# Second layer's heads: score products and value products of neighbouring groups alternate

## What was changed

The function with the four score products and the one with the twelve value products are each cut into four pieces. In the turn of group g they are issued alternately: one score product of g, then three heads of the value products of g - 1. The waits keep their conditions but stand with the piece that opens them: the wait for `combine(g - 2)` and for the scaled values stands now after the first score product and not after the fourth. The output step that stood between scores and values moves behind both. Shapes, banks and counts of instructions are the same.

```diff
--- before.py
+++ after.py
@@ -1077,24 +1077,28 @@
                                                QK[:, g, i * HALF:(i + 1) * HALF], ident[0:GW, 0:GW])
                 last.then_inc(l1_T, 1)
 
-            def head_A(g):
-                pe.wait_ge(l1_Tc, (HH + 1) * (g + 1))
-                for half, c0, c1, b, at in SCORES:
-                    if g and at == 0:
-                        pe.wait_ge(l1_Am, 3 * (g - 1) + b - 2)
-                    last = nc.tensor.matmul(bank[b][0:GW, at * GW:(at + c1 - c0) * GW], kT1[g % 2][:, half, :],
-                                            qT1[g % 2][:, half, c0:c1, :].rearrange("p c q -> p (c q)"),
-                                            start=True, stop=True)
-                    if (at + c1 - c0) == 4:
-                        last.then_inc(l1_A, 1)
-
-            def head_O(g):
-                pe.wait_ge(l1_vw, g // 2 + 1)
-                if g:
-                    pe.wait_ge(l1_ow, 2 * g)
-                else:
-                    pe.wait_ge(l1_read, CHAIN_AT[-1])
-                for h in range(HEADS):
+            def head_scores(g, piece):
+
+                half, c0, c1, b, at = SCORES[piece]
+                if piece == 0:
+                    pe.wait_ge(l1_Tc, (HH + 1) * (g + 1))
+                if g and at == 0:
+                    pe.wait_ge(l1_Am, 3 * (g - 1) + b - 2)
+                last = nc.tensor.matmul(bank[b][0:GW, at * GW:(at + c1 - c0) * GW], kT1[g % 2][:, half, :],
+                                        qT1[g % 2][:, half, c0:c1, :].rearrange("p c q -> p (c q)"),
+                                        start=True, stop=True)
+                if (at + c1 - c0) == 4:
+                    last.then_inc(l1_A, 1)
+
+            def head_values(g, quarter):
+
+                if quarter == 0:
+                    pe.wait_ge(l1_vw, g // 2 + 1)
+                    if g:
+                        pe.wait_ge(l1_ow, 2 * g)
+                    else:
+                        pe.wait_ge(l1_read, CHAIN_AT[-1])
+                for h in range(3 * quarter, 3 * quarter + 3):
                     if h % 4 == 0:
                         pe.wait_ge(l1_Am, 3 * g + h // 4 + 1)
                     last = nc.tensor.matmul(
@@ -1134,16 +1138,16 @@
                     head_T(g + 1)
                 for i in outs[0:1]:
                     head_out(i)
-                head_A(g)
-                for i in outs[1:2]:
-                    head_out(i)
-                if g:
-                    head_O(g - 1)
-                for i in outs[2:3]:
+                for piece in range(4):
+                    head_scores(g, piece)
+                    if g:
+                        head_values(g - 1, piece)
+                for i in outs[1:3]:
                     head_out(i)
                 for i in CHAIN_IN[g] if g < len(CHAIN_IN) else ():
                     chain(i)
-            head_O(GROUPS - 1)
+            for quarter in range(4):
+                head_values(GROUPS - 1, quarter)
             transposes(3, 0)
             head_out(7)
             pe.wait_ge(l1_Oc, GROUPS)
```

## The program it belongs to

```python
kv = einsum('blhd,blhe->blhde', k, v)
F_t = cumsum(exp_s[..., None] * kv, axis=1)
G_t = cumsum(s_i[..., None] * kv, axis=1)
H_t = cumsum(kv, axis=1)
M = alpha[..., None] * F_t + beta[..., None] * G_t + gamma[..., None] * H_t
out = einsum('blhd,blhde->blhe', q, M)
mu = mean(out, axis=-1, keepdims=True)
var = mean(square(out - mu), axis=-1, keepdims=True)
out = ((out - mu) / sqrt(var + 1e-05)).reshape(B, L, D) @ Wo.T
```

## Baseline

| what | value |
|---|---|
| time, median of 3 runs | 589.78 us (589.35 to 591.24) |
| the profiled execution: its own time | 595.79 us |
| the profiled execution: span of the trace | 594.0 us |
| TensorE matmul, busy | 534.2 us (90% of the span), 3430 instructions |
| VectorE, busy | 384.9 us (65%) |
| mean granted TensorE clock | 0.919 of full |
| score products (L1085) | 88 instructions, 36.7 us, from 369.5 to about 458 us of the span |
| value products (L1100) | 264 instructions, from 379.1 to about 463 us |

### Profiler output for the unedited kernel

One profiled execution on the slowest core, in us unless ns is written; L12 is line 12 of the kernel. 1 busy time (PEld: TensorE's weight loads), 2 busy tenths in 40 slices (PEclk: granted clock), 3 DMA queues, 4 the chain that ended last, 5 costly groups with the idle time before them and its releaser, 6 DMA issues. The chain is left out here.

```text
span 594.0 us, 9773 instructions
## 1 busy us (share of the span) xinstructions
PE 534.2 (90%) x3430; PEld 503.7 (85%) x3430; DVE 384.9 (65%) x934; ACT 255.7 (43%) x531; POOL 225.5 (38%) x186
## 2 busy tenths in 40 slices
PE   5799897889999999999999797995998688999996
PEld 5789786779999999999998696773776678999995
DVE  1666748726656666665664964899676676466675
ACT  0357551226446535544641158553532135344432
POOL 1403103717556765765665025554233100021300
PEclk9999968979999999999999799897568699799999
DMA  8740002754456756755743230000201000000001
GB/s 348 266 168 2 1 1 68 285 161 165 165 198 238 272 193 232 260 200 196 255 149 121 66 147 2 0 2 0 74 2 57 16 0 2 2 0 1 2 0 61
DMA packets 22634, 65.03 MB, mean 109 GB/s; under 512 B 6432, under 2 KB 15008, under 8 KB 19776
## 3 DMA queue, kind: packets, MB, share of 16 engines
q1 hardware_dynamic: 20192, 59.55, 28.4%
q0 software_dynamic: 2400, 4.93, 2.4%
HBM read 55.50 MB, written 8.97 MB: 109 GB/s over the span
## 5 line engine op out<-in xcount | busy, mean ns | idle before, releaser
L725 POOL TENSOR_TENSOR w0l<-stage,w0h 128x768 fp32r<-128x768 f32 x34 | 62.5, 1837 | 86.7 <-ACT w0h L709 69.2
L682 PE MATMUL bank<-w0d,a0h 128*128 128x192 f32 x492 | 87.4, 334 | 5.6 <-issue 3.3
L682 PEld LDWEIGHTS bank<-w0d,a0h 128*128 128x128 f32 x492 | 81.8, 194 | 8.3 <-issue 5.4
L757 DVE TENSOR_SCALAR a0t<-bank 128x256 f32<-128x256 f32 (+1 forms) x114 | 50.7, 445 | 43.2 <-PE bank L662 40.2
L736 ACT ACTIVATE bank<-bank 128x256 f32<-128x256 f32 x96 | 35.3, 368 | 85.0 <-PE bank L662 76.8
L662 PE MATMUL bank<-XWh,w0h 128*128 128x256 f32 x192 | 56.2, 293 | 0.0
L662 PE MATMUL bank<-XWh,w0t 128*128 128x256 f32 x192 | 54.5, 284 | 0.0
L662 PE MATMUL bank<-XWh,w0l 128*128 128x256 f32 x192 | 53.9, 281 | 0.0
L662 PE MATMUL bank<-XWl,w0h 128*128 128x256 f32 x192 | 53.9, 281 | 0.0
L662 PE MATMUL bank<-XWl,w0t 128*128 128x256 f32 x192 | 53.8, 280 | 0.0
L445 PE MATMUL bank<-X,w1h 128*128 128x384 f32 x144 | 49.8, 346 | 1.7 <-DVE a1hf L600 1.7
(11 more groups left out here) (257 smaller groups left out, 1323.9 us busy)
## 6 DMA issues: line engine op xcount, KB each, us to landing
stage<-moe0w SPq DMA_DIRECT2D x18, 1536.0 KB
w0d<-moe0d SPq DMA_DIRECT2D x18, 576.0 KB, 4.0
stage<-moe1w SPq DMA_DIRECT2D x4, 1056.0 KB, 4.8
marked_rows<-zero SPq DMA_DIRECT2D x4, 772.0 KB, 13.0
patch<-patches SPq DMA_DIRECT2D x4, 768.0 KB, 7.9
XR<-marked_rows SPq DMA_DIRECT2D x16, 192.0 KB, 3.5
G<-slots_out SPq DMA_DIRECT2D x6, 288.0 KB, 4.7
XR<-marked_rows SPq DMA_DIRECT2D x16, 65.0 KB, 3.7
```

The source lines that it names most:

```text
L682: last = nc.tensor.matmul(dst, A0["h"][qpar][:, fc, t * P:(t + 1) * P], W0[par]["down"][:, fc, :], start=(fc == these[0]), stop=(fc == the ...
L725: ins = engine.tensor_tensor(W0[par]["l"][:, mat, :], src, W0[par]["h"][:, mat, :].bitcast(F32), ALU.subtract)
L757: nc.vector.tensor_scalar(A0["t"][fc % 2][:, 0:width], bank[2 + fc % 2][:, 0:width], LIMIT, -LIMIT, ALU.min, ALU.max).then_inc(S0["clip_re ...
```

## On the chip

New time over old: 1.0352, so slower.

The changed kernel took 614.04 us (median of 10 runs, 610.46 to 618.62). The kernel before took 594.92 us (10 runs, the three above among them, 589.35 to 603.43). The ratio is 1.0352, 95% interval 1.0297 to 1.0407: about 20 us slower. The profiled execution of the changed kernel took 610.77 us, its span is 608.9 us and its mean granted clock 0.877, against 594.0 us and 0.919.

What follows compares the result with a forecast made beforehand. It took VectorE to bound the early turns, TensorE at half clock the later ones, and a dependent chain the end. 589.8 + 0.4 + 0.4 = 590.6 us, range 586.0 to 595.0.

Steps and rivals of the forecast that it cites:

- TensorE streams the same products with the same weight loads, so where TensorE bounds I expect nothing.: Score and value products where TensorE bounds the stage: no work is removed, so no change in time; only waits move.
- The wait in the third turn: Turn of group 2: TensorE idles about 1.9 us after the first scores; turn ends near 388.8 instead of 387.3 us.
- taken back because VectorE comes late to the masks: Early turns: the 1.5 us delay stays off the critical path; TensorE's 3.37 us wait before group 5 takes it back.
- an earlier gap could bring half clock into the early turns: Early turns, the costly case: half clock comes earlier, about 593 us; slower by over 0.3% had chance 0.34.
- The end of the stage: Last turn: the third bank's mask (0.54 us) precedes the combination, so the last value products start about 0.4 us later.
- A further 0.4 us: Turns of groups 7 to 9 and their moved output steps: another 0.4 us added.

## Afterwards

### Why the prediction was wrong

The kernel was forecast at 590.6 us, 0.8 us slower, and became 3.5% slower (1.0297 to 1.0407).

The main cause: alternation takes away the rows, the four score products of a group issued one behind the other, with which TensorE returned from half clock to full. The changed kernel ran its score and value products at half clock from about 377 us to their end near 480 us, and from the first score product to the last value product it took 117.3 us instead of 93.9 us. Shown by: alternating only in the last five turns, ahead of which no wait had moved, cost 0.9 to 2.1%; alternating in all turns but the third, whose idle time was thereby gone, cost 1.2 to 2.8%; and with the row put back in two turns of the changed kernel the fallen clock rose in just those two. That last kernel's time, 608.91 us, is not clear of the changed kernel's: its clock fell again after each rise. Over all traces the clock rose with 15 of 19 whole rows that began at half clock, and in none of 23 alternating turns that did.

The steps of the prediction, one by one:

- "TensorE streams the same products with the same weight loads, so where TensorE bounds I expect nothing." This step failed. The products do cost the same at the same clock: a turn's scores and values take 8.54 us at half clock in either order. But the step took the clock as given, while the order of the products is what brings it back. It held for the work and not for the time.
- The wait in the third turn, where the value products now wait behind one score product for the combination in front: 1.9 us of idling were forecast, 2.00 us were measured. That this would be taken back because VectorE comes late to the masks failed too. The clock fell in that gap, so TensorE became the limit at once and VectorE's masks waited for it instead (34.7 us for score products from 380 us on, against 5.6 us before). TensorE's waits of 3.37 and 4.61 us in the turns behind it were indeed gone, and still the scores of the seventh turn came 10.1 us later after the first ones than before (58.2 us, not 48.1). With these waits moved alone, and the order kept, the kernel took 602.06 us against 593.19 us, 0.05 to 2.1% slower: the gap is a part of the loss, the smaller one at the middle of the interval.
- The clock stood in the prediction only as a sentence on either side: an earlier gap could bring half clock into the early turns, "about 593 us". The fall was right; the size was off. 593 is 2.4 us over the forecast, less than the 3.7 us that half clock costs in a single turn (8.54 us less the 4.8 us at full clock). The clock stayed down for nine turns and the last values, and the stage took 23.4 us more.
- The end of the stage: the last value products were to start 0.4 us later, because the last bank of scores comes only three heads before the end of a turn and its mask delays the combination. They waited 0.60 us behind the value products in front, in both kernels; at half clock the last three heads take 0.98 us and cover the mask. This term was nil; whether it holds at full clock no run shows, as every alternating kernel ended the stage at half clock.
- A further 0.4 us was added for three late turns and their moved output steps. Such steps stand between scores and values in two turns only, and what they added did not come out by itself: TensorE waited 0.44 us once for a copy that an output needs, and 0.39 us once in the kernel before.

On the clock itself, the trace before already held the warning: from 418 to 440 us TensorE was busy without a break at half clock, and full clock returned in a turn's row of score products, though not in the two rows ahead of it. To read it, one asks not whether the engine was busy but which work stood just before each rise. The Trainium skill, page "TensorE: Matmul & The Clock Gate", section "What's actually happening", says that "the default state is throttled, and activity releases the throttle". The falls in idle stretches (behind waits of 3.37 and 4.61 us before, of 2.00 us after) agree with it. The stay does not: busy for 39.99 of 40 us, the engine was granted half clock throughout. Here the measurement decides; being busy by the trace was not enough. Full clock came back only at about 493 us, in the next stage's products of 384 columns.

### What to carry to other kernels

Before threading short products between long ones, look up what TensorE ran just before its granted clock rose, and keep that stretch in one piece. A wait moved ahead of work that used to cover it is priced by what the clock does after the gap, not by the length of the gap: 2.0 us of idling opened some 100 us at half clock here, where no row followed, and some 27 us up to a first return in the kernel with the waits moved alone. Where two orders have equal product times, compare the granted clock by stretch before calling them equal.

### What the runs showed of the hardware that was not expected

- TensorE can stay at half clock with almost no visible idle time: it was busy for 39.99 of 40 us at a granted clock of 0.50, and none of 23 alternating turns that began at half clock raised it.
- A whole row of four score products does not always raise the clock: 4 of 19 did not, two of them in the kernel before, in which the turns of groups 6 and 7 ran at half clock throughout. Why these did not was not settled.
- The clock can fall with hardly any idle time: once, at about 385 us in the kernel that alternates only from its seventh turn on, it fell behind the twelve value products after a longest gap of 0.54 us. Gaps of the same length in the kernel before were not followed by a fall. Gaps of 2.0 us were followed by one wherever a moved wait made them at full clock. What the chip counts was not settled.
